# Two graph-attention layers: the next pair's score matmuls issued behind the attended product instead of at the head of the next step

### Which function is being tuned?

```python
def layer0(x, graph_mask, gamma, beta, w_qkv, w_out, b_out):
    h = layernorm(x) * gamma + beta
    q, k, v = split(h @ w_qkv.T)                    # 8 heads of 64
    scores = einsum('bihd,bjhd->bhij', q, k) * SCALE
    scores = where((graph_mask | eye)[:, None], scores, -1e9)
    return einsum('bhij,bjhd->bihd', softmax(scores), v) @ w_out.T + b_out

def layer1(x, adj, Wq, Wk, Wv, Wo, bo):             # 4 heads of 64
    sim = einsum('bhid,bhjd->bhij', x @ Wq, x @ Wk) * scale
    sim = where(adj[:, None], sim, -finfo.max)
    return einsum('bhij,bhjd->bhid', softmax(sim), x @ Wv) @ Wo + bo

x = x + layer0(relu(layernorm(x)), adj, ...)
x = x + layer1(relu(layernorm(x)), adj, ...)
```

### What was edited?

TensorE issues the score matmuls of the next step's pair directly after the attended product of a step, ahead of that step's late jobs. Before, they came behind the late jobs, as the first thing of the next step. The number of instructions of each kind and the order on all other engines stay as they are.

```diff
@@ class Turn
+        def next(self):
+            return Turn(self.first + 1, self.register)
@@ TensorE
             def one_turn(turn):
                 for s in range(STEPS):
-                    if has_step(turn, s):
-                        score(turn, s)
                     if has_step_before(turn, s):
                         turn_probs(turn, s)
                     for j in EARLY[s]:
                         job(turn, j)
                     if has_step_before(turn, s):
                         attend(turn, s)
+                    ahead, s_ahead = (turn, s + 1) if s + 1 < STEPS else (turn.next(), 0)
+                    if has_step(ahead, s_ahead):
+                        score(ahead, s_ahead)
                     for j in LATE[s]:
                         job(turn, j)
```

### What did one profiled run look like?

The page is one execution under the profiler, slowest core; times in us unless marked ns, Lnnn a source line. Parts: engine busy times, 40 slices in busy tenths (PEclk is TensorE's granted clock), DMA queues, the critical chain, the costliest instruction groups (busy, mean ns, idle before and its releaser), DMA issues.

```text
span 1260.1 us, 32205 instructions
## 1 busy us (share of the span) xinstructions
PE 1191.6 (95%) x9856; PEld 979.1 (78%) x9856; DVE 918.1 (73%) x3845; ACT 845.8 (67%) x2470; POOL 548.2 (44%) x650
## 2 busy tenths in 40 slices
PE   4899999999999999999999999999999999999986
PEld 3678887887878878787887878878788787888864
DVE  5788776777767788776777777777776787777663
ACT  2677766676767667676676666767676676777773
POOL 1344534444434444344444344444344443444442
PEclk9999999999999999999999999999999999999998
DMA  4001100001000100000011001010001010000000
GB/s 154 22 18 31 31 23 14 29 25 30 23 23 17 30 25 30 22 21 22 25 29 30 21 14 29 25 30 27 24 13 30 25 29 22 24 19 23 18 12 19
DMA packets 45809, 34.00 MB, mean 27 GB/s; under 512 B 19344, under 2 KB 44688, under 8 KB 45712
## 3 DMA queue, kind: packets, MB, share of 16 engines
q1 hardware_dynamic: 27728, 28.32, 7.4%
q10 hardware_dynamic: 17984, 4.72, 1.6%
HBM read 24.64 MB, written 8.39 MB: 26 GB/s over the span
## 4 chain that ended last, share of the span: by engine, by line
PE 82%; issue 6%; POOL 4%; DVE 4%; ACT 3%; DMA 0%; DVEq 0%; POOLq 0%; ACTq 0%
PE jobs L831 42%; PE attended L822 14%; PE scores_even L781 10%; PE turned_even L796 7%; PE turned_odd L796 6%; POOL probs L384 3%; PE jobs L904 2%; ACT probs L462 1%; PE scores_odd L781 1%; DVE stats L613 1%; POOL ln_scale L393 1%; DVE masked L573 1%; ACT attn_hi L481 1%; DVE weights_lo L549 0%; ACT probsT L472 0%
## 5 line engine op out<-in xcount | busy, mean ns | idle before, releaser
L384 POOL TENSOR_TENSOR probs<-probs,inverse 128x512 f32<-128x512 f32 x384 | 399.2, 1040 | 592.4 <-DVE inverse L600 592.4
L462 ACT ACTIVATE probs<-masked,shift 128x256 f32<-128x256 f32 x768 | 381.5, 500 | 101.9 <-DVE shift L583 101.8
L822 PE MATMUL attended<-probsT,values 128*64 128x256 f32 x1536 | 209.5, 394 | 6.7 <-ACT probsT L472 6.7
L472 ACT ACTIVATE probsT<-turned_even 128x512 f32<-128x512 f32 x192 | 114.2, 595 | 138.3 <-PE turned_even L796 138.2
L831 PE MATMUL jobs<-h0T_hi,weights_hi 128*128 128x256 f32 x512 | 156.0, 305 | 7.6 <-DVE weights_lo L549 6.0
L600 DVE RECIPROCAL inverse<-sums 128x2 f32<-128x2 f32 x384 | 62.6, 163 | 134.4 <-ACT probs L462 134.4
L573 DVE CUSTOM_DVE_ANT_0 masked<-scores_odd,mask 128x256 f32<-128x256 f32 x384 | 159.7, 417 | 0.0
L573 DVE CUSTOM_DVE_ANT_0 masked<-scores_even,mask 128x256 f32<-128x256 f32 x384 | 146.7, 419 | 12.3 <-issue 12.3
L822 PEld LDWEIGHTS attended<-probsT,values 128*64 128x64 f32 x1536 | 94.4, 137 | 68.7 <-issue 21.6
L796 PE MATMUL turned_even<-identity,probs 128*128 128x128 f32 x768 | 127.1, 288 | 20.1 <-POOL probs L384 20.1
L462 ACT ACTIVATION_READ_ACCUMULATOR probs<-masked,shift 128x1 f32 x768 | 145.5, 190 | 0.0
(11 more groups left out here) (85 smaller groups left out, 3424.0 us busy)
## 6 DMA issues: line engine op xcount, KB each, us to landing
x_in<-in_x SPq DMA_DIRECT2D x32, 256.0 KB, 2.8
x_again<-in_x SPq DMA_DIRECT2D x32, 256.0 KB, 2.7
out_x<-y SPq DMA_DIRECT2D x32, 256.0 KB, 2.2
adj<-in_adj ACTq DMA_DIRECT2D x64, 64.0 KB, 2.0
weights<-in_w SPq DMA_DIRECT2D x1, 1024.0 KB, 5.9
weights<-in_w SPq DMA_DIRECT2D x1, 768.0 KB, 11.1
weights<-in_w SPq DMA_DIRECT2D x1, 512.0 KB, 8.3
bias_rows<-in_bias ACTq DMA_DIRECT2D x2, 256.0 KB, 7.6
```

What stands on the lines that cost most here:

```text
L384: pool.tensor_tensor(pair, pair, inverse[:, s % 2, head, :].unsqueeze(2).to_broadcast([P, T, N]), ALU.mult).then_inc(probs_written, 1)
L462: last = act.activation(probs[:, s % 2, head, t, :], masked[:, s % 2, head, t, :], ACT.Exp, bias=shift[:, s % 2, head, t:t + 1], scale=SCA ...
L472: act.activation(probsT[:, k, head, :, :], turned[head][:, :].rearrange("p (t n) -> p t n", t=T), ACT.Copy).then_inc(probsT_written, 1)
L822: last = pe.matmul(attended[HEAD * head:HEAD * (head + 1), 0:N], v, probsT[:, k, head, t, :], start=(t == 0), stop=(t == T - 1))
```

### How long did it take before?

| what | value |
|---|---|
| time, median of 3 runs | 1265.36 us (1263.73 to 1269.06) |
| span of the profiled execution | 1260.1 us (no other time of that execution is given) |
| TensorE matmul busy | 1191.6 us, 95% of the span |
| VectorE, ScalarE, GpSimd busy | 918.1, 845.8, 548.2 us |
| chain that ended last | PE 82%, issue 6%, POOL 4%, DVE 4%, ACT 3% |
| idle of PE before turned_even (L796), released by POOL probs (L384) | 20.1 us in 20 waits |
| idle of PE before turned_odd (L796), released by POOL probs (L384) | 13.0 us in 22 waits |
| idle of PE before scores_even (L781), released by DVE maxima (L573) | 5.8 us in 13 waits |
| mean granted TensorE clock | 0.991 |

### What was predicted before the run?

TensorE was taken to bound the full turns, running without a gap in the stretch read. Some 0.2 us of waits in each of two steps, 0.4 to 0.5 a turn, over 26 turns add 10 to 13 us: 1275 us, range 1262 to 1290.

### Did it help?

The edit cost 2.7% of the run time.

The changed kernel takes 1300.99 us (median of 4 runs, 1298.59 to 1301.57) against 1264.55 us before (4 runs, 1262.68 to 1269.06). The ratio is 1.0274, 95% interval 1.0249 to 1.03: 36.4 us more.

What follows compares the result with a forecast made beforehand.

Steps and rivals of the forecast that it cites:

- the one that was named: Late job ends about 0.9 us later; VectorE makes its low part before the next masking, moving the softmax chain back.
- the slack in the sum: GpSimd's odd scalings end 0.74 and 0.59 us before the odd turned matmuls; delay exceeds this by some 0.2 us each.
- called the other pairs safe: Only two steps of six were said to have less slack than the chain's delay of 0.65 to 0.9 us.
- the 0.65 to 0.9 us of the forecast: Predicted move back of masking, exponentials, inversion and scaling against TensorE, where the late job is a qk or a turn.
- 26 turns were counted: Waits of 0.4 to 0.5 us over 26 full turns, 10 to 13 us; thin turns may lose a little.
- strongest way to the other side: Scores 1.6 us earlier halve TensorE's 33.1 us of probability waits, slack holds elsewhere: 1249 us; faster by over 0.5%: 0.12.
- early scores cost TensorE something in themselves: Rival from the experiments: single-buffered scores issued early wait for the preceding ones to be taken; no chance given.
- the loss lies at the loop's back edge: Rival from the experiments: VectorE restarts 2.7 us late there and early scores no longer hide it; no chance given.

### Why the direction was right and the size nearly four times too small

The forecast was 1275 us, 10 us more than before; the kernel took 1300.99 us, 36.4 us more. The main cause is the one that was named. Late jobs are the matmuls that TensorE runs behind the attended product, and with the change behind the early scores too. Where VectorE works on the result of a late job, it takes the next pair's scores only behind that job's low part. In the undisturbed turns the late job now ends 1.0 us later against the turned matmuls that follow (0.84 us ahead of their start before, 0.16 us behind it now), and the chain of masking, exponentials, inversion and scaling reaches TensorE too late. A new order of VectorE is enough to take the loss away: with the scores taken ahead of the low part the changed kernel took 1264.59 us. With the scores early only in the step whose late job VectorE doesn't touch, nothing was lost: 1264.89 us against 1268.19 us. With them early only ahead of one qk projection the kernel took 1284.97 us.

What failed is the slack in the sum. The prediction let the scaling of a pair's odd head end 0.74 and 0.59 us ahead of the turned matmuls that need it, in pairs 2 and 4, called the other pairs safe, and so counted 0.4 to 0.5 us of waits a turn. These numbers came from one turn behind the loop's back edge, and from the list of the chain that ended last. That list starts a group where the one before it ends; by TensorE's timeline the same matmuls start 0.16 us earlier (613.24 and 625.60 us). And the turn was no usual one. At its head TensorE had waited 1.30 and 0.72 us for probabilities, then the granted clock was at 0.50 (1.2 GHz) from 599.9 to 603.3 us, and the step from pair 0 to pair 1 took 8.86 us instead of 6.43. In that time the other engines' chain got ahead of TensorE; pair 1's slack, for one, was 1.86 us. The next turn of the same trace is undisturbed and has other slack. GpSimd, VectorE and TensorE there, kernel before:

```profile
643.09 1.27 POOL L423 TENSOR_TENSOR residual<-x_mid,bias_rows 128x512 f32<-128x512 f32 x1
...
643.74 0.91 DVE L725 TENSOR_SCALAR mask<-adj 128x512 bf16<-128x512 uint8 x1
...
648.64 1.04 POOL L384 TENSOR_TENSOR probs<-probs,inverse 128x512 f32<-128x512 f32 x1 [0.19 <-DVE inverse L600]
...
649.77 0.62 PE L796 MATMUL turned_odd<-identity,probs 128*128 128x128 f32 x4
```

Pair 2's scaling ends at 649.68 us, 0.09 us ahead of its turned matmuls, which is next to none: 0.05 us is the distance when TensorE does wait. A GpSimd addition held the mask conversion, which took 0.91 us instead of the 0.42 us of the turn that was read, where the addition had ended before. For pair 4 the slack in this turn is 0.38 us, and for pair 1, which was called safe, 0.66 us. The scalings of pairs 1, 2 and 4 moved back by 1.00, 0.81 and 0.86 us, measured from the preceding pair's turned matmuls, which is near the 0.65 to 0.9 us of the forecast. With the slack of this turn and the prediction's own 0.9, 0.9 and 0.8 us its sum becomes 0.24 + 0.81 + 0.42, or 1.5 us a turn. The undisturbed turn grew by 1.42 us, from 36.55 to 37.97 us. That the two come so close is in part luck, as terms that were left out cancel. Measured against a version of the changed kernel without these waits (35.78 us a turn; masks behind the taking, pairs 1 and 2 taken ahead of the low part, the banks of two jobs exchanged), the changed order adds 2.2 us of waits and itself saves 0.77 us. By terms:

- Pairs 2 and 4 were counted with 0.2 us each. Pair 2's step is 0.75 us longer. Pair 4's is 0.34 us longer, and 0.45 us more come one step earlier, where the scores of pair 5, now early, wait for those of pair 4 to be taken. That is the same late chain and no second cost: with the scores of pair 5 alone put back the kernel took 1301.23 us, and the wait came back before pair 4's turned matmuls.
- Pair 1, called safe, is 0.30 us longer.
- One wait of another kind was left out: an early job, the output projection of layer 1, waits for its PSUM bank, which the late job, now later, still holds: 0.37 us.
- Left out on the other side: without a wait the six steps are 0.05 to 0.17 us shorter in the new order, 0.77 us a turn.
- 26 turns were counted; the waits are in the unrolled turns too, about 31.

So 31 turns of 1.42 us make 44 us, less 7 us at the back edges. The strongest way to the other side, that TensorE's 33.1 us of waits for probabilities lie in steps that follow the scores directly, had something in it: the waits of the even head fell from 20.1 to 4.4 us, and a back edge costs 2.72 us instead of 3.28. It is small beside the rest. The clock had no part in the difference: it fell to 0.50 at 5 of the 12 back edges in both traces.

That early scores cost TensorE something in themselves is refuted by the reordered version (1246.48 us, 1.8% under the kernel before, with the same early scores). Its gain is not all VectorE's: in the undisturbed turns TensorE waits for nothing in the kernel before (36.55 us) and in this version (35.78 us), so the difference is TensorE's own order. What the masks behind the taking and the exchanged banks would give with TensorE's order of before was not run. That the loss lies at the loop's back edge is refuted by loop passes of four turns instead of two: 1239.14 us before, 1286.23 us changed, 47 us apart instead of 36.

### What carries over to other kernels?

When one engine's work is moved ahead, ask what it pushes back, and find the consumers of that in the fixed order of every other engine: the moved result is worth nothing while its reader stands behind the delayed one, and both orders have to be changed together (either alone cost 36 or 73 us here; together they cost nothing, and fitted further, with the masks behind the taking and two banks exchanged, they gained 22 us). Read a chain's slack in each step of several turns, and from the start of the waiting instruction in the timeline: in the turn that was read it was 0.58 us, in the undisturbed turns 0.09. Then subtract every buffer and bank that the delayed work holds on to. A wait that is taken away at one place may only be the first sight of a late chain; see whether it comes back at the next.

### What did the runs show of the hardware?

TensorE's matmuls stand further apart where the shape of its tiles changes. A step before goes through 128x128 (turned, early), 128x64 (attended), 128x128 (late), 64x128 (scores) and back to 128x128; with the scores behind the attended product the sequence has one change less. TensorE's timeline of the kernel before:

```profile
605.53 0.28 PE L831 MATMUL jobs<-h0T_lo,weights_hi 128*128 128x256 f32 x1
605.65 0.28 PE L831 MATMUL jobs<-h0T_hi,weights_lo 128*128 128x256 f32 x1
605.86 0.38 PE L781 MATMUL scores_even<-qk_hi 64*128 64x256 f32 x1
```

Matmuls of the late job follow each other by 0.12 us, the first score matmul follows the last one by 0.21 us. In the reordered version the turned matmuls follow the late job, and its five steps with a late job are 0.09 to 0.17 us shorter than before. The step without one, from 4 to 5, is 0.05 us shorter: its two groups of turned matmuls, now behind a late job, start 0.44 us apart, and behind scores 0.49. That the change of tile shape is the cause is argued from these distances; no run isolated it. The Trainium skill, TensorEngine Tiling (Array Packing), Key Properties, says that changing the tiling mode drains TensorE; the trace agrees in direction, with about 0.1 us for a change (estimated from the 0.21 and 0.12 us).

VectorE can be held for the length of a GpSimd instruction. The shift of 128x2 elements that takes 0.16 us elsewhere took 0.90 us when a GpSimd addition of 1.28 us had started 0.41 us ahead of it, and ended at 671.89 us, 0.03 us behind the addition. The mask conversion that takes 0.42 us elsewhere started under another addition with 0.62 us of it to run (kernel before) or 0.44 us (changed), took 0.91 or 0.72 us, and ended 0.29 or 0.28 us behind it. The Trainium skill, SBUF — State Buffer, section "SBUF: two separate sides", has these two engines share a pair of ports as an exclusive lock for a whole instruction, not as shared bandwidth; the trace agrees, as the conversion ends at the same distance behind the addition, however long it lay under it, and isn't merely stretched.

At each back edge of the loop VectorE's first instruction comes 2.7 us late with nothing that it waits for (list of waits, VectorE, changed kernel with two turns in a pass, then with four):

```profile
DVE stats L616 <- issue: 32.4, 12, 2.9
```

```profile
DVE stats L616 <- issue: 13.5, 5, 2.9
```

Seven back edges fewer took 29 us off the kernel before (to 1239.14 us, ratio 0.9772), 4.1 us for each. The spans of the two traces differ by 22.6 us, 3.2 for each. TensorE's clock may be the rest, which is not shown: the runs of the kernel before that the ratio is taken from had a mean granted clock of 0.982 to 0.987, its trace 0.991, and the runs with four turns 0.991 to 0.992.

The granted TensorE clock can fall behind a back edge. In the kernel before it was at 0.50 (1.2 GHz) behind 5 of the 12 back edges, after the waits of TensorE there. One of them is the turn that the prediction was read from (stretch in us, its length, PE, PEld, DVE, ACT and POOL busy, granted clock, DMA share, GB/s):

```profile
599.90:603.30 3.40, 3.40 (x19) 3.18 (x19) 3.26 (x17) 3.12 (x10) 0.39 (x1) 0.50 0.00 0
```
